# Row statistics of the last layer: one bn_stats instruction over two interleaved rows

## The chip, the cores and the metric

The kernel runs on one core of one Trainium2 chip. A core has five engines with instruction streams of their own: PE (TensorE, matrix products), DVE (VectorE), ACT (ScalarE), POOL (GpSimd) and SP (SyncE, here only DMA issues). They meet through semaphores. The metric is the device time of one execution in microseconds; the median of three timed executions is used. A separate execution was recorded by the hardware profiler, and all rows below are from that one.

## The reference

A gated graph network with four layers on 50000 nodes of 128 features, and a layer norm at the end. The edges are sorted by destination, and each node has a loop edge.

```python
for l in range(4):
    m = x @ weight[l]
    agg = segment_sum(m[src], dst, num_segments=n_nodes)
    x = gru_cell(agg, x, w_ih, w_hh, b_ih, b_hh)
y = x_in + (x + x_in)          # two residuals of the input rows
mean = y.mean(axis=-1); var = y.var(axis=-1)
out = (y - mean) / sqrt(var + 1e-5)
```

## The kernel before

Nodes are cut into 100 blocks of 500 (`NB`), a block being 125 partitions times 4 rows (`RPP`) of 128 features. Every layer runs over the 100 blocks: the first ten (`opening`) and the last ten are written out, those between run in a hardware loop whose body holds ten steps (`UNROLL`). Buffers rotate over 5 blocks (`RING`). Here *turn* means five blocks.

The order of instructions on each engine is written by hand, and nothing is scheduled by a planner. In a step of block b, DVE does `r_times_hn`, `new_state` of block b-1, `n_argument`, `aggregate` of block b+2 (tile `aggT`), then in the last layer `remainder` and `row_stats` of block b-2 (tiles `y_rows`, `bn`), then `difference`, `low_part` of block b+2 (tile `a_lo`; it reads `aggT` and `a_hi`, both in SBUF) and `product` (L1417). PE forms the gate products of the block and the edge sums of block b+2. ACT does the gates, the roundings and the final scaling `normalise`.

POOL does in its step b: `split_h` of block b+3 (tile `h_lo`, from `hT` and `h_hi`, both in SBUF), once per turn `root` (tile `rstd`, a power of minus one half), and three indirect DMAs that gather the edges' rows for block b+5 (`gather`, L683).

The layer norm of the last layer works by turns. For each of a block's four rows `bn_stats` leaves six numbers: count, mean and sum of squared deviations of the elements at even places, and the same for the odd places. `moments` (three instructions) and `squared_difference` (one) put the halves of five blocks together, `variance` makes `veps`; POOL's `root` makes `rstd` of it, `shift` makes `nmr`, and ACT scales the rows by `rstd` and `nmr`. In the step where `variance` is done, `moments` stands between `row_stats` and `difference`, and `squared_difference` behind `difference`. `root` follows one step later on POOL, and `shift` two steps later on DVE, behind `r_times_hn`.

Of the kernel before, what the change touches and what calls it, by code (L numbers as in the profile page):

```python
# [9 lines left out]
ALU = mybir.AluOpType  # L10
# [4 lines left out]
D = 128  # L15
ROWS = 125
SIXTEENTHS = 112
RPP = 4
# [13 lines left out]
RING = 5  # L32
UNROLL = 10
# [42 lines left out]
def build(nc, x, src, dst, weight, w_ih, w_hh, b_ih, b_hh, out):  # L76
# [26 lines left out]
    with ctx:  # L103
        def sb(name, shape, dt=F32):
            return ctx.enter_context(nc.sbuf_tensor(name, shape, dt))
# [4 lines left out]
        def sem(name):  # L110
            return ctx.enter_context(nc.semaphore(name))
# [100 lines left out]
        tmp_a, tmp_b, tmp_c = three(new_flat, 0), three(new_flat, 1), three(y_flat, 0)  # L212
        key_i = three(y_flat, 1).bitcast(I32)
        wide_a, wide_b, wide_c = new_flat[:, 0:EC], new_flat[:, EC:2 * EC], y_flat[:, 0:EC]
        bn = sb("bn", [ROWS, UNROLL, RPP, 6])
        mv = sb("mv", [ROWS, UNROLL, RPP, 4])
        veps = sb("veps", [ROWS, UNROLL, RPP])
        rstd = sb("rstd", [ROWS, UNROLL, RPP])
        nmr = sb("nmr", [ROWS, UNROLL, RPP])
# [110 lines left out]
        s_o = sem("rows_ready")  # L330
        s_y = sem("residual_added")
        s_bn = sem("row_stats")
        s_mv = sem("row_moments")
        s_eps = sem("variance_plus_eps")
        s_rstd = sem("rstd_made")
        s_nmr = sem("shift_made")
# [888 lines left out]
        def _(dve):  # L1225
# [212 lines left out]
            def row_stats(b, u):  # L1438

                dve.wait_ge(s_y, b + 1)  # L1440
                for k in range(RPP):
                    last = v.bn_stats(bn[:, u, k, :], y_rows[:, u, k * D:(k + 1) * D])  # L1442
                last.then_inc(s_bn, 1)

            def moments(s, k, blocks_done):
                dve.wait_ge(s_bn, blocks_done)
                v.tensor_tensor(mv[:, s, :, 0], bn[:, s, :, 1], bn[:, s, :, 4], ALU.add)
                v.scalar_tensor_tensor(mv[:, s, :, 1], bn[:, s, :, 2], D * EPS, bn[:, s, :, 5], ALU.add, ALU.add)
                v.tensor_tensor(mv[:, s, :, 2], bn[:, s, :, 1], bn[:, s, :, 4], ALU.subtract).then_inc(s_mv, 1)

            def squared_difference(s, k):
                dve.wait_ge(s_mv, 2 * k + 1)
                v.scalar_tensor_tensor(mv[:, s, :, 3], mv[:, s, :, 2], 0.25, mv[:, s, :, 2],
                                       ALU.mult, ALU.mult).then_inc(s_mv, 1)

            def variance(s, k):

                dve.wait_ge(s_mv, 2 * k + 2)
                v.scalar_tensor_tensor(veps[:, s, :], mv[:, s, :, 1], 1.0 / D, mv[:, s, :, 3],
                                       ALU.mult, ALU.add).then_inc(s_eps, 1)  # L1460

            def shift(s, k):

                dve.wait_ge(s_rstd, k + 1)
                v.scalar_tensor_tensor(nmr[:, s, :], mv[:, s, :, 0], -0.5, rstd[:, s, :],  # L1465
                                       ALU.mult, ALU.mult).then_inc(s_nmr, 1)

            def fast_path():
                for l in range(L):
# [14 lines left out]
                    def step(i, u, first, last):  # L1484
                        b = UNROLL * i + u
                        if first:
                            if l == 0:
                                select(1)
                            first_aggregate(l, 0, l == 0)
                            first_low_part(l, 0)  # L1490
                            first_aggregate(l, 1, l == 0)
                            first_low_part(l, 1)
                            first_aggregate(l, 2, l == 0)
                            first_low_part(l, 2)
                            if l == 0:
                                for c in range(2, RAMP):
                                    select(c)

                        added = final and exists_before(i, u, ROWLAG)
                        half = half_done(i, u, RING + ROWLAG) if final else None  # L1500
                        shifted = half_done(i, u, OUTLAG) if final else None
                        ramp = isinstance(i, int) and i == 0 and u < RAMP
                        if last:
                            renew(*after(i, u, -1))
                        if ramp and u:
                            renew(*after(i, u, -1))
                        if ramp and u == 3:
                            aggregate(l, 4, 4)
                        r_times_hn(l, b, u)
                        if shifted:  # L1510
                            shift(*shifted)
                        if not ramp and not last:
                            renew(*after(i, u, -1))
                        n_argument(l, b, u)
                        if ramp and u == 3:
                            low_part(l, 4, 4)
                        summed = after(i, u, 1 if ramp else 2)[:2] if exists(i, u, 2) else None
                        if summed and not (ramp and u == 3):
                            aggregate(l, *summed)
                        if added and not ramp:  # L1520
                            remainder(*after(i, u, -ROWLAG))
                            row_stats(*after(i, u, -ROWLAG)[:2])
                        if half:
                            moments(*half, RING * (half[1] + 1))
                        if l == 0 and exists(i, u, RAMP) and not ramp:
                            select(after(i, u, RAMP)[0])
                        difference(l, b, u)
                        if half:
                            squared_difference(*half)
                        if not opening(i) and exists(i, u, 3) and not final:  # L1530
                            low_gathered(l, *after(i, u, 3)[:2])
                        coming = on_from(l, i, u, PRE)
                        coming = coming if coming and halved(coming[0]) else None
                        if coming and not ramp and not last:
                            low_h(*coming[:3])
                        if summed and not (ramp and u == 3):
                            low_part(l, *summed)
                        if ramp and u == 3:
                            aggregate(l, 5, 5)
                        product(l, b, u)  # L1540
                        if coming and ramp:
                            low_h(*coming[:3])
                        if half:
                            variance(*half)
                        if ramp and u == 3:
                            low_part(l, 5, 5)
                        if opening(i) and not unsplit(l, b + 3):
                            low_gathered(l, *after(i, u, 3)[:2])
                        if added and ramp:
                            remainder(*after(i, u, -ROWLAG))  # L1550
                            row_stats(*after(i, u, -ROWLAG)[:2])
                        if l == 0 and ramp:
                            select(RAMP + u)
                        if last:
                            renew(b, u, i)
                            if coming:
                                low_h(*coming[:3])
                            if not final:
                                dve.wait_ge(s_pO, (l + 1) * NB)
                                dve.wait_ge(s_store[u % RING], 32 * (TURNS * (l + 1) - 1))  # L1560
                                v.tensor_copy(o_rows[:, u % RING, 2 * D:RPP * D],
                                              pH[0:ROWS, 2 * D:RPP * D]).then_inc(s_ohalf, 1)

                    blocks(dve, step)
                    if final:
# [8 lines left out]

                        ahead = slice(RING, UNROLL - LATE), TURNS - 1
                        late = slice(UNROLL - LATE, UNROLL), TURNS
                        moments(*ahead, NB - LATE)
                        squared_difference(*ahead)
                        variance(*ahead)
                        for k in range(LATE, 0, -1):  # L1580
                            remainder(NB - k, UNROLL - k, GROUPS - 1)
                            row_stats(NB - k, UNROLL - k)
                        shift(*ahead)
                        moments(*late, NB)
                        squared_difference(*late)
                        variance(*late)
                        for k in range(RING, LATE, -1):
                            last_rows(k)
                        shift(*late)
# [3 lines left out]
            def general_path():  # L1593
                dve.wait_ge(s_zero, 9)
                v.memset(pA[:, 0:SELW], 0.0).then_inc(s_clear, 1)
                for l in range(L):
# [25 lines left out]
                    def one(b, first):  # L1622
# [7 lines left out]
                        if l == L - 1:  # L1630
                            residual(b, 0, 1, b + 2)
                            row_stats(b, 0)
                            one_row = slice(0, 1), b
                            moments(*one_row, b + 1)
                            for work in (squared_difference, variance, shift):
                                work(*one_row)

                    one_by_one(dve, one)

# [31 lines left out]
```

## Time and profile before

| | us |
|---|---|
| timed executions | 2329.54, 2330.25, 2333.68 |
| their median | 2330.25 |
| span of the profiled execution, first to last instruction | 2327.4 |
| DVE busy in the profiled execution | 2175.6 (93%) |
| PE busy | 2229.5 (96%) |
| ACT busy | 1842.3 (79%) |
| POOL busy | 1719.4 (74%) |

No device time of the profiled execution itself is given, only its span; the median of the timed ones is 2.85 us above that span, for what lies ahead of the first instruction and behind the last. The last layer's row statistics run from 1746.2 us to 2314.1 us of the span, about a quarter of it.

### The profile page before, as it was taken

The page shows a single profiled execution, that of the slowest core. Times are in us where ns is not written, and L with a number is a line of the kernel's source. Part 1 is how long each engine was busy: PE and PEld are TensorE (multiplying, and loading weights), DVE is VectorE, ACT ScalarE, POOL GpSimd, SP SyncE. Part 2 cuts the span into 40 slices and gives each one's busy share as a digit, 9 for nine tenths or more (in the row PEclk, how much of TensorE's full clock was granted, in tenths as well). Part 3 has the DMA queues.
Part 4 walks back from the last instruction along what each step waited for, and adds up shares of the span by engine and source line. Part 5 has one row for each costly group of instructions (what it writes and reads, how often), then busy time and mean ns, then how long its engine had stood idle before and what let it go on. Part 6 is the DMA issues. An engine that isn't in the chain of part 4 may idle for free.

```text
span 2327.4 us, 49180 instructions
## 1 busy us (share of the span) xinstructions
PE 2229.5 (96%) x11728; PEld 1898.3 (82%) x11728; DVE 2175.6 (93%) x4211; ACT 1842.3 (79%) x3483; POOL 1719.4 (74%) x1654
## 2 busy tenths in 40 slices
PE   3999999999999999999999999999989999999996
PEld 2888888888878888888878888888877888888885
DVE  7899999999879999999969999999969999999998
ACT  1688888888768888888857888888856888888886
POOL 3877777777487777777558777777748888888884
PEclk7999999999999999999999999999999999999998
DMA  2455555555545555555545555555544555555554
GB/s 58 120 155 160 158 160 161 158 160 160 157 131 173 171 173 172 174 172 173 166 127 172 172 171 172 173 174 171 174 130 122 159 156 155 155 155 154 155 155 118
DMA packets 277064, 362.45 MB, mean 156 GB/s; under 512 B 107754, under 2 KB 186586, under 8 KB 276980
## 3 DMA queue, kind: packets, MB, share of 16 engines
q1 hardware_dynamic: 238118, 309.12, 43.5%
q0 software_dynamic: 38784, 52.30, 9.7%
q8 instruction: 32, 0.52, 0.1%
q14 instruction: 52, 0.43, 0.1%
q10 hardware_dynamic: 78, 0.08, 0.0%
HBM read 208.71 MB, written 179.20 MB: 167 GB/s over the span
## 4 chain that ended last, share of the span: by engine, by line
PE 66%; DVE 18%; issue 10%; ACT 2%; DMA 2%; POOL 1%; DVEq 1%; SPq 0%; ACTq 0%; POOLq 0%
PE pZ L847 17%; PE pR L847 8%; PE pHN L847 8%; PE pA L835 8%; PE pO L929 5%; PE pIN L847 4%; PE pA L847 4%; DVE bn L1442 3%; PE pR L891 3%; PE pR L888 3%; PE pR L889 3%; DVE diff L1411 3%; DVE aggT L1381 3%; DVE y_rows L1435 2%; PE pH L786 2%
## 5 line engine op out<-in xcount | busy, mean ns | idle before, releaser
L683 POOL DMA_INDIRECT gath<-state,idx x900 | 931.4, 1035 | 264.6 <-issue 255.8
L660 POOL TENSOR_TENSOR h_lo<-hT,h_hi 128x500 fp32r<-128x500 f32 (+1 forms) x400 | 375.8, 940 | 200.5 <-ACT h_hi L1050 149.7
L683 POOL DMA_INDIRECT gath<-in_x_dram,idx x300 | 321.9, 1073 | 101.8 <-issue 68.7
L1080 ACT ACTIVATE rg<-pR,bsum 128x500 f32<-128x500 f32 x400 | 269.7, 674 | 112.2 <-PE pR L891 100.2
L1400 DVE SCALAR_TENSOR_TENSOR narg<-pHN,bhh,rg 128x500 f32<-128x500 f32 x400 | 292.3, 731 | 44.9 <-ACT rg L1080 44.1
L1372 DVE TENSOR_TENSOR a_lo<-aggT,a_hi 128x500 fp32r<-128x500 f32 x396 | 271.5, 686 | 0.3
L1062 ACT CAST sel<-sel 128x504 fp32r (+1 forms) x400 | 245.9, 615 | 31.6 <-DVE flag_i L1356 29.5
L1417 DVE TENSOR_TENSOR diff<-pZ,diff 128x500 f32<-128x500 f32 x400 | 267.7, 669 | 0.8
L1381 DVE TENSOR_TENSOR aggT<-pA,hT 128x500 f32<-128x500 f32 x396 | 263.8, 666 | 1.7 <-PE pA L835 1.6
L1088 ACT ACTIVATE pZ<-pZ,bsum 128x500 f32<-128x500 f32 x400 | 256.1, 640 | 0.0
L1067 ACT CAST a_hi<-aggT 128x500 fp32r<-128x500 f32 x396 | 235.6, 595 | 6.5 <-DVE aggT L1381 6.5
L1084 ACT ACTIVATE pIN<-narg,bih 128x500 f32<-128x500 f32 x200 | 136.5, 682 | 126.7 <-DVE narg L1407 119.2
L1084 ACT ACTIVATE pA<-narg,bih 128x500 f32<-128x500 f32 x200 | 136.4, 682 | 121.4 <-DVE narg L1407 115.4
L929 PEld LDWEIGHTS pO<-ident,newT 128*125 128x125 f32 x1388 | 202.8, 187 | 30.7 <-issue 3.1
L929 PE MATMUL pO<-ident,newT 128*125 128x128 f32 x1388 | 208.8, 273 | 0.3 <-DVE newT L1426 0.2
L847 PE MATMUL pZ<-a_hi,wf_hi 128*128 128x500 f32 x400 | 181.0, 452 | 14.5 <-DVE diff L1417 11.5
L835 PE MATMUL pA<-sel,g_lo 128*128 128x168 f32 x810 | 194.7, 275 | 0.0
L835 PE MATMUL pA<-sel,g_hi 128*128 128x168 f32 x810 | 186.2, 264 | 4.1 <-DVE g_lo L1360 4.1
L847 PE MATMUL pR<-h_hi,whh_hi 128*128 128x500 f32 x400 | 189.9, 475 | 0.0
L1050 ACT CAST h_hi<-hT 128x500 fp32r<-128x500 f32 x300 | 179.9, 600 | 0.0
L1112 ACT ACTIVATE o_rows<-y_rows,nmr,rstd 125x128 f32<-125x128 f32 x364 | 159.2, 486 | 19.0 <-DVE nmr L1465 19.0
L1094 ACT COPY o_rows<-pO 125x512 f32<-125x512 f32 x297 | 174.1, 586 | 0.0
(211 smaller groups left out, 6384.1 us busy)
## 6 DMA issues: line engine op xcount, KB each, us to landing
columns<-newT SPq DMA_DIRECT2D x300, 250.0 KB, 2.3
hT<-columns SPq DMA_DIRECT2D x300, 250.0 KB, 2.7
state<-o_rows SPq DMA_DIRECT2D x300, 224.0 KB
x_rows<-in_x_dram SPq DMA_DIRECT2D x200, 224.0 KB
out_dram<-o_rows SPq DMA_DIRECT2D x91, 224.0 KB
gath<-state,idx POOLq DMA_INDIRECT x900, 2.4
state<-o_rows SPq DMA_DIRECT2D x297, 26.0 KB
idx<-edge_src SPq DMA_DIRECT2D x395, 1.5 KB
```

The source lines that it names most:

```text
L660: nc.gpsimd.tensor_tensor(part_of(h_lo, u)[:, cols], hT[:, u % RING, cols], part_of(h_hi, u)[:, cols].bitcast(F32), ALU.subtract).then_inc ...
L683: pool.indirect_dma_start(out=gath[:, u % RING, j, :], out_offset=None, in_=states[l], in_offset=bass.IndirectOffsetOnAxis(ap=idx[:, u % R ...
L835: last = nc.tensor.matmul(to, rows, cols, start=begins, stop=ends)
L847: last = nc.tensor.matmul(bank, w, xx, start=begins and k == 0, stop=ends and k == len(passes) - 1)
L929: last = nc.tensor.transpose(bank[0:ROWS, k * D:(k + 1) * D], newT[:, u % RING, k * CP:k * CP + ROWS], ident[:, :])
L1080: nc.scalar.activation(rg[:, :], pR[:, 0:COLS], ACT.Sigmoid, bias=bsum[:, 0:1]).then_inc(s_r, 1)
L1084: nc.scalar.activation(n_bank(u), narg[:, :], ACT.Tanh, bias=bih[:, 2:3]).then_inc(s_n, 1)
L1088: nc.scalar.activation(pZ[:, 0:COLS], pZ[:, 0:COLS], ACT.Sigmoid, bias=bsum[:, 1:2]).then_inc(s_z, 1)
L1372: v.tensor_tensor(by_rows(a_lo[:, u % RING, :]), sums_of if summed else by_rows(aggT[:, :]), by_rows(a_hi[:, u % RING, :].bitcast(F32)), A ...
L1381: v.tensor_tensor(by_rows(aggT[:, :]), sums_of, by_rows(hT[:, u % RING, :]), ALU.add).then_inc(s_agg, 1)
L1400: v.scalar_tensor_tensor(narg[:, :], pHN[:, 0:COLS], bhh[:, 2:3], rg[:, :], ALU.add, ALU.mult).then_inc(s_t1, 1)
L1417: v.tensor_tensor(diff[:, :], pZ[:, 0:COLS], diff[:, :], ALU.mult).then_inc(s_e, 1)
```

## The change

`bn_stats` treats the elements at even and at odd places apart. The change feeds it two rows in turn: element 0 of the first row, element 0 of the second, element 1 of the first, and so on. Its two groups of three numbers are then count, mean and sum of squared deviations of two whole rows. A block takes two instructions of 256 elements where it took four of 128. `bn` holds three numbers per row, and `moments`, `squared_difference`, the tile `mv` and the semaphore `s_mv` go away. `variance` is one `tensor_scalar` from `bn`, and `shift` reads the mean from `bn`.

```diff
-                for k in range(RPP):
-                    last = v.bn_stats(bn[:, u, k, :], y_rows[:, u, k * D:(k + 1) * D])
+                for r in range(0, RPP, 2):
+                    pair = y_rows[:, u, r * D:(r + 2) * D].rearrange("p (k d) -> p d k", k=2)
+                    last = v.bn_stats(bn[:, u, r:r + 2, :].rearrange("p k c -> p (k c)"), pair)
                 last.then_inc(s_bn, 1)
...
-            def moments(s, k, blocks_done):
-                dve.wait_ge(s_bn, blocks_done)
-                v.tensor_tensor(mv[:, s, :, 0], bn[:, s, :, 1], bn[:, s, :, 4], ALU.add)
-                v.scalar_tensor_tensor(mv[:, s, :, 1], bn[:, s, :, 2], D * EPS, bn[:, s, :, 5], ALU.add, ALU.add)
-                v.tensor_tensor(mv[:, s, :, 2], bn[:, s, :, 1], bn[:, s, :, 4], ALU.subtract).then_inc(s_mv, 1)
...
-            def squared_difference(s, k):
-                dve.wait_ge(s_mv, 2 * k + 1)
-                v.scalar_tensor_tensor(mv[:, s, :, 3], mv[:, s, :, 2], 0.25, mv[:, s, :, 2],
-                                       ALU.mult, ALU.mult).then_inc(s_mv, 1)
...
-                dve.wait_ge(s_mv, 2 * k + 2)
-                v.scalar_tensor_tensor(veps[:, s, :], mv[:, s, :, 1], 1.0 / D, mv[:, s, :, 3],
-                                       ALU.mult, ALU.add).then_inc(s_eps, 1)
+                dve.wait_ge(s_bn, blocks_done)
+                v.tensor_scalar(veps[:, s, :], bn[:, s, :, 2], 1.0 / D, EPS, ALU.mult, ALU.add).then_inc(s_eps, 1)
...
-                v.scalar_tensor_tensor(nmr[:, s, :], mv[:, s, :, 0], -0.5, rstd[:, s, :],
+                v.scalar_tensor_tensor(nmr[:, s, :], bn[:, s, :, 1], -1.0, rstd[:, s, :],
                                        ALU.mult, ALU.mult).then_inc(s_nmr, 1)
```

DVE's stream before, in the loop of the last layer, at the step of a turn that makes the variance (`bn` to `mv` to `veps`):

```order
1109 L1435 SCALAR_TENSOR_TENSOR y_rows<-x_rows,pO 125x512
1110 L1440 REGISTER_ALU
1111 L1442 BN_STATS bn<-y_rows 125x6 x4
1112 L1446 ISA
1113 L1447 TENSOR_TENSOR mv<-bn 125x20
1114 L1448 SCALAR_TENSOR_TENSOR mv<-bn 125x20
1115 L1449 TENSOR_TENSOR mv<-bn 125x20
1116 L1411 TENSOR_TENSOR diff<-hT,pIN 128x500
1117 L1452 ISA
1118 L1453 SCALAR_TENSOR_TENSOR mv<-mv 125x20
1119 L1372 TENSOR_TENSOR a_lo<-aggT,a_hi 128x500
1120 L1417 TENSOR_TENSOR diff<-pZ,diff 128x500
```

The variance follows there at once, as row 1122, `veps<-mv`. The same place in DVE's stream of the changed kernel:

```order
1105 L1433 SCALAR_TENSOR_TENSOR y_rows<-x_rows,pO 125x512
1106 L1438 REGISTER_ALU
1107 L1441 BN_STATS bn<-y_rows 125x6 x2
1108 L1409 TENSOR_TENSOR diff<-hT,pIN 128x500
1109 L1370 TENSOR_TENSOR a_lo<-aggT,a_hi 128x500
1110 L1415 TENSOR_TENSOR diff<-pZ,diff 128x500
1111 L1446 ISA
1112 L1447 TENSOR_SCALAR veps<-bn 125x20
```

Four instructions are gone from the step, and nothing else has moved; in the other four steps of a turn only the count of `bn` differs. At the end of DVE's work, behind the last step, the changed kernel has:

```order
1296 L1447 TENSOR_SCALAR veps<-bn 125x12
1297 L1433 SCALAR_TENSOR_TENSOR y_rows<-x_rows,pO 125x512
1298 L1441 BN_STATS bn<-y_rows 125x6 x2
1299 L1433 SCALAR_TENSOR_TENSOR y_rows<-x_rows,pH 125x512
1300 L1441 BN_STATS bn<-y_rows 125x6 x2
1301 L1452 SCALAR_TENSOR_TENSOR nmr<-bn,rstd 125x12
1302 L1447 TENSOR_SCALAR veps<-bn 125x8
1303 L1555 TENSOR_SCALAR y_rows<-y_rows,rstd,nmr 125x128 x6
```

Before, each of these two `veps` had the four `mv` instructions ahead of it. The streams of PE, ACT, POOL and SP are the same in both kernels but for line numbers.

## Rows read from the trace of the kernel before

**Rows 1.** Last layer, 40 us: busy PE, PEld, DVE, ACT, POOL; clock, DMA share, GB/s

```profile
2000.00:2040.00 40.00, 38.98 (x195) 32.16 (x195) 39.76 (x95) 34.14 (x71) 34.11 (x31) 1.00 0.55 154
```

**Rows 2.** DVE's timeline, variance step: start, duration, line, tiles

```profile
2007.88 0.87 DVE L1442 BATCH_NORM_STATS2 bn<-y_rows 125x6 f32<-125x128 f32 x4
2008.67 0.19 DVE L1447 TENSOR_TENSOR mv<-bn 125x20 f32<-125x20 f32 x1
...
2008.98 0.67 DVE L1411 TENSOR_TENSOR diff<-hT,pA 128x500 f32<-128x500 f32 x1
2009.56 0.19 DVE L1453 SCALAR_TENSOR_TENSOR mv<-mv 125x20 f32<-125x20 f32 x1
2009.67 0.67 DVE L1372 TENSOR_TENSOR a_lo<-aggT,a_hi 128x500 fp32r<-128x500 f32 x1
2010.26 0.67 DVE L1417 TENSOR_TENSOR diff<-pZ,diff 128x500 f32<-128x500 f32 x1
2010.85 0.18 DVE L1459 SCALAR_TENSOR_TENSOR veps<-mv 125x20 f32<-125x20 f32 x1
```

**Rows 3.** DVE's timeline, two and three steps later

```profile
2017.25 0.18 DVE L1465 SCALAR_TENSOR_TENSOR nmr<-mv,rstd 125x20 f32<-125x20 f32 x1
...
2021.18 0.67 DVE L1372 TENSOR_TENSOR a_lo<-aggT,a_hi 128x500 fp32r<-128x500 f32 x1
2021.77 0.67 DVE L1417 TENSOR_TENSOR diff<-pZ,diff 128x500 f32<-128x500 f32 x1
...
2027.42 0.67 DVE L1417 TENSOR_TENSOR diff<-pZ,diff 128x500 f32<-128x500 f32 x1
```

**Rows 4.** POOL's timeline over the same turn

```profile
2012.57 3.57 POOL L666 TENSOR_TENSOR rstd<-veps,mhalf 125x20 f32<-125x20 f32 x1
...
2020.02 1.27 POOL L660 TENSOR_TENSOR h_lo<-hT,h_hi 128x500 fp32r<-128x500 f32 x1
2021.45 1.29 POOL L683 DMA_INDIRECT gath<-state,idx  x1 [0.16 <-issue]
...
2038.11 1.00 POOL L683 DMA_INDIRECT gath<-state,idx  x1 [0.30 <-issue]
...
2041.46 3.57 POOL L666 TENSOR_TENSOR rstd<-veps,mhalf 125x20 f32<-125x20 f32 x1
```

**Rows 5.** What POOL waited for, 1800 to 2300 us: total, times, longest

```profile
POOL gath L683 <- issue: 65.1, 252, 0.3
POOL h_lo L660 <- DVE diff L1417: 1.8, 1, 1.8
```

**Rows 6.** POOL's timeline, the first and the eighteenth root

```profile
1781.30 3.59 POOL L666 TENSOR_TENSOR rstd<-veps,mhalf 125x20 f32<-125x20 f32 x1
...
2272.65 3.58 POOL L666 TENSOR_TENSOR rstd<-veps,mhalf 125x20 f32<-125x20 f32 x1
```

**Rows 7.** Timeline of DVE and POOL, end of the last layer's opening

```profile
1788.77 1.27 POOL L660 TENSOR_TENSOR h_lo<-hT,h_hi 128x500 fp32r<-128x500 f32 x1
1788.87 1.72 DVE L1372 TENSOR_TENSOR a_lo<-aggT,a_hi 128x500 fp32r<-128x500 f32 x1
...
1790.51 0.67 DVE L1417 TENSOR_TENSOR diff<-pZ,diff 128x500 f32<-128x500 f32 x1
```

**Rows 8.** Timeline of DVE and POOL in the first layer

```profile
115.21 2.22 DVE L1372 TENSOR_TENSOR a_lo<-aggT,a_hi 128x500 fp32r<-128x500 f32 x1
...
115.59 1.29 POOL L660 TENSOR_TENSOR h_lo<-hT,h_hi 128x500 fp32r<-128x500 f32 x1
...
117.35 0.67 DVE L1417 TENSOR_TENSOR diff<-pZ,diff 128x500 f32<-128x500 f32 x1
```

**Rows 9.** DVE groups in the setup: busy us, mean ns, idle before

```profile
L1240 DVE CAST cand<-sel 125x25 f32<-125x25 int32 x1 | 0.2, 191 | 6.1 <-DMA sel<-in_dst_dram 6.1
...
L1241 DVE CAST stat<-sel 125x1 f32<-125x1 int32 x1 | 0.2, 154 | 0.0
```

**Rows 10.** ACT's timeline at the end

```profile
2309.09 10.09 ACT L1121 ACTIVATE y_rows<-y_rows,nmr,rstd 125x128 f32<-125x128 f32 x26
```

More of the change, by code:

```diff
@@ L214, in build @@
         wide_a, wide_b, wide_c = new_flat[:, 0:EC], new_flat[:, EC:2 * EC], y_flat[:, 0:EC]
-        bn = sb("bn", [ROWS, UNROLL, RPP, 6])
-        mv = sb("mv", [ROWS, UNROLL, RPP, 4])
+        bn = sb("bn", [ROWS, UNROLL, RPP, 3])
         veps = sb("veps", [ROWS, UNROLL, RPP])
@@ L332, in build @@
         s_bn = sem("row_stats")
-        s_mv = sem("row_moments")
         s_eps = sem("variance_plus_eps")
@@ L1440, in row_stats, with variance @@
                 dve.wait_ge(s_y, b + 1)
-                for k in range(RPP):
-                    last = v.bn_stats(bn[:, u, k, :], y_rows[:, u, k * D:(k + 1) * D])
+                for r in range(0, RPP, 2):
+                    pair = y_rows[:, u, r * D:(r + 2) * D].rearrange("p (k d) -> p d k", k=2)
+                    last = v.bn_stats(bn[:, u, r:r + 2, :].rearrange("p k c -> p (k c)"), pair)
                 last.then_inc(s_bn, 1)
-            def moments(s, k, blocks_done):
+            def variance(s, blocks_done):
                 dve.wait_ge(s_bn, blocks_done)
-                v.tensor_tensor(mv[:, s, :, 0], bn[:, s, :, 1], bn[:, s, :, 4], ALU.add)
-                v.scalar_tensor_tensor(mv[:, s, :, 1], bn[:, s, :, 2], D * EPS, bn[:, s, :, 5], ALU.add, ALU.add)
-                v.tensor_tensor(mv[:, s, :, 2], bn[:, s, :, 1], bn[:, s, :, 4], ALU.subtract).then_inc(s_mv, 1)
-            def squared_difference(s, k):
-                dve.wait_ge(s_mv, 2 * k + 1)
-                v.scalar_tensor_tensor(mv[:, s, :, 3], mv[:, s, :, 2], 0.25, mv[:, s, :, 2],
-                                       ALU.mult, ALU.mult).then_inc(s_mv, 1)
-            def variance(s, k):
-                dve.wait_ge(s_mv, 2 * k + 2)
-                v.scalar_tensor_tensor(veps[:, s, :], mv[:, s, :, 1], 1.0 / D, mv[:, s, :, 3],
-                                       ALU.mult, ALU.add).then_inc(s_eps, 1)
+                v.tensor_scalar(veps[:, s, :], bn[:, s, :, 2], 1.0 / D, EPS, ALU.mult, ALU.add).then_inc(s_eps, 1)
             def shift(s, k):
                 dve.wait_ge(s_rstd, k + 1)
-                v.scalar_tensor_tensor(nmr[:, s, :], mv[:, s, :, 0], -0.5, rstd[:, s, :],
+                v.scalar_tensor_tensor(nmr[:, s, :], bn[:, s, :, 1], -1.0, rstd[:, s, :],
                                        ALU.mult, ALU.mult).then_inc(s_nmr, 1)
@@ L1522, in step @@
                             row_stats(*after(i, u, -ROWLAG)[:2])
-                        if half:
-                            moments(*half, RING * (half[1] + 1))
                         if l == 0 and exists(i, u, RAMP) and not ramp:
@@ L1527, in step @@
                         difference(l, b, u)
-                        if half:
-                            squared_difference(*half)
                         if not opening(i) and exists(i, u, 3) and not final:
@@ L1543, in step @@
                         if half:
-                            variance(*half)
+                            variance(half[0], RING * (half[1] + 1))
                         if ramp and u == 3:
@@ L1576, in fast_path @@
                         late = slice(UNROLL - LATE, UNROLL), TURNS
-                        moments(*ahead, NB - LATE)
-                        squared_difference(*ahead)
-                        variance(*ahead)
+                        variance(ahead[0], NB - LATE)
                         for k in range(LATE, 0, -1):
@@ L1583, in fast_path @@
                         shift(*ahead)
-                        moments(*late, NB)
-                        squared_difference(*late)
-                        variance(*late)
+                        variance(late[0], NB)
                         for k in range(RING, LATE, -1):
@@ L1633, in one @@
                             one_row = slice(0, 1), b
-                            moments(*one_row, b + 1)
-                            for work in (squared_difference, variance, shift):
-                                work(*one_row)
+                            variance(one_row[0], b + 1)
+                            shift(*one_row)
                     one_by_one(dve, one)
```

## The prediction, made before the changed kernel had run

> **What bounds the kernel now.** I read the busy times by stretch first, then the timelines of DVE and POOL over one turn, then the list of waits. Only the last layer is touched. There DVE is busy for 39.76 of 40 us and PE for 38.98 [rows 1], so DVE looks like the bound. It is not alone. In 500 us POOL waited once, 1.8 us, for anything but its own issue gaps [rows 5]: it never stands still either. Its turn is a fixed sum of gathers, `h_lo` and one `root`, 2041.46 - 2012.57 = 28.89 us [rows 4], and over 17 turns (2272.65 - 1781.30) / 17 = 28.90 us [rows 6]. Two engines that both run without a pause and keep the same period to 0.01 us must be coupled, and no semaphore wait shows it.
>
> The coupling is in the durations. At the end of the opening `a_lo` takes 1.72 us instead of 0.67: it starts 0.10 us behind POOL's `h_lo`, and the next DVE instruction starts at 1790.51, 0.47 us after `h_lo` ends (1788.77 + 1.27 = 1790.04) [rows 7]. In the steady turn the same pair meets again: `h_lo` ends at 2020.02 + 1.27 = 2021.29, and `product` starts at 2021.77, 0.48 later [rows 3, 4]. So a DVE instruction with two SBUF inputs waits, inside its own duration, for a POOL instruction with two SBUF inputs. In the other direction POOL's gather of 2021.45 takes 1.29 instead of 1.00 (the 2038.11 one): it started while that late `a_lo` was running, and went on when it was nearly through, at about 1.29 - 1.00 + 2021.45 = 2021.74 [rows 3, 4]. I conclude that POOL paces the last layer and DVE is held to it once a turn; DVE by itself is just as long, since here `a_lo` is held for only some hundredths of a us (0.59 to the next instruction, as at 2009.67) [rows 2, 3].
>
> **The change, part by part.** *Removed combination.* The three `moments` shift `difference` from 2008.67 to 2008.98, 0.31 us; `squared_difference` costs 2009.67 - 2009.56 = 0.11. Together 0.42 us of DVE a turn [rows 2]. `veps` stays, about 0.1 us, with one input in place of two: 0 to 0.1 either way, taken as 0.
>
> *Row statistics.* Four instructions of 128 elements take 2008.67 - 2007.88 = 0.79 us, 0.198 each [rows 2]. `a_lo` with 500 columns holds DVE for 2010.26 - 2009.67 = 0.59 [rows 2]. The slope is (0.59 - 0.198) / 372 = 1.05 ns a column, the fixed part 0.064. An instruction of 256 elements then takes 0.333, two take 0.67, and a block saves 0.12 to 0.13 us. That is the lower end of the price, reading at full rate. The trace has no instruction that reads two places 512 bytes apart in turn. The nearest row is a cast that reads 25 int32 words 24 words apart: 191 ns against 154 for one element, 37 / 24 = 1.54 ns an element [rows 9]. At that price a pair takes 256 x 1.54 + 64 = 458 ns, two 0.92, and a block loses 0.13. I take the full rate: 1.54 is from one instruction of 25 elements, in which a few ns of start-up weigh much, and it also writes a word per element, where `bn_stats` reads one stream and writes six numbers.
>
> The Trainium skill speaks against this choice. DVE Microarchitecture Reference, Measured stream behaviour on trn2, says that a port streams at full rate only over runs of at least two adjacent words, and gives 1.73 ns a column for one source that hops at every element. By that a pair would take 507 ns, and DVE's turn would be 0.7 us longer in place of 1.0 shorter. The same place adds that a one-source read alternating between two regions, with few writes, ran at the full rate, which is nearer to `bn_stats`. No run here shows either yet.
>
> *On DVE's own time* a turn is 5 x 0.125 + 0.42 = 1.05 us shorter. *On the path* that is hardly anything, since POOL paces. The new phase: `nmr` comes after four of the five savings and the combination, 2017.25 - 0.92 = 2016.33; `rstd` ends at 2012.57 + 3.57 = 2016.14, so `nmr` needn't wait. The `a_lo` of 2021.18 comes at 2020.13, 0.11 us behind the start of `h_lo` (2020.02), and is held until that ends: 1790.51's case again, by nearly the same 0.10 [rows 3, 4, 7]. `product` stands at 2021.77 as before. The 1.05 us saved in a turn is waited in that one `a_lo`. What is queued behind it is `product`, and behind that PE's z product; both come as late as today.
>
> From there a plain block takes 2027.42 - 2021.77 = 5.65 now [rows 3], 5.525 then. `product` three blocks on is at 2021.77 + 3 x 5.525 = 2038.35, its `a_lo` 0.59 earlier at 2037.76. POOL's gather of 2038.11 [rows 4] now starts inside that `a_lo`, 0.35 after its start; the stretched gather above went on 0.56 after its `a_lo` would have started unhindered had the port been free (2021.74 - 2021.18). So it is held for about 0.2 us, and POOL's turn grows by 0.2; bounds are 0 (no overlap) and 0.29 (the stretch of today). With 17 turns [rows 6]: +3.4 us (0 to 4.9).
>
> *Opening and end.* Up to the first `root` six blocks' statistics are done, but `h_lo` and gathers of POOL already run back to back there: 0 to 6 x 0.125 = 0.75 saved, taken as 0.4. Behind the last held `a_lo` (about 2281) POOL has little left to do, and DVE leads until ACT starts its last row of 26 scalings at 2309.09, which run without a gap for 10.09 us to the final stores [rows 10]. Five row statistics and one combination lie there: 5 x 0.125 + 0.42 = 1.05, taken as 1.0. The two later combinations lie beside ACT's run and cost nothing.
>
> Sum against the profiled span: 2327.4 + 3.4 - 0.4 - 1.0 = 2329.4. The timed median lies 2.85 above the span, so I say 2332.2.
>
> **Rivals.** *A, the interleaved read is slow.* At 1.54 ns DVE's own turn is 28.90 + 5 x 0.13 - 0.42 = 29.13, and DVE becomes the pacer: 0.23 x 17 = +4, plus up to 0.29 a turn for meetings with POOL at new places, +5: 2334 to 2339. By the rule of the skill above the whole would be some 12 us, 2342. For it: the cast's row. Against it: one stream, hardly any writes. This ends slower.
>
> *B, `a_lo` wins the race.* Once the turn is 0.2 longer, `rstd` ends at 2016.34 in the old phase, `nmr` waits for it and `a_lo` starts some 3.8 us later, at 2020.17, with `h_lo` at 2020.22: a near tie. If `a_lo` went first, `h_lo` would wait some 0.5 us; the next block's pair has the same spacing (5.52 against 5.53 us on POOL) and would cost 0.5 more, and the one after would hold `a_lo` for 1 us. Then a turn is 30 us or a little over, 17 x 1.1 to 1.4 = +19 to +24: about 2352. Against it: in the first layer an `a_lo` that started 0.38 us ahead of `h_lo` was held until `h_lo`'s end all the same (115.59 + 1.29 + 0.47 = 117.35) [rows 8].
>
> *C, no meeting is left.* If `a_lo` and gathers never overlap, POOL's turn is 28.90 - 0.29 = 28.61: -4.9, and with opening and end -6.3, so 2324. Against it: a DVE that is faster than POOL must run into it once a turn, and a held `a_lo` always ends into the gather behind `h_lo`.
>
> *D, POOL doesn't pace.* If DVE alone set the time, 17 x 1.05 + 1.4 = -19: 2311. Against it stand the lengthened `a_lo` and POOL's unbroken row.
>
> **Numbers.** My forecast (POOL paces, DVE's saving is waited away) 0.52, spanning 2328.8 to 2333.7; A 0.29; B 0.08; C 0.07; D 0.04. No more than 0.2% (4.7 us) can be told from no change. The forecast lies inside that but for 0.03 above; of A, 0.06 is inside and 0.23 above; C and D are faster. That gives same 0.55, slower 0.34, faster 0.11. The range 2327 to 2343 holds the forecast and A, and leaves out B, C and D.
>
> **What would show it.** In the profile after: two `bn_stats` in 0.67 us a block (A: 0.9 or more); a turn from `root` to `root` between 28.9 and 29.2; one `a_lo` a turn lasting about 1.7 us beside `h_lo`, at the variance's second step after; a gather three blocks on of about 1.2 us; ACT and PE without new waits. I am wrong if the turn falls under 28.8 (C, D), if `bn_stats` of a pair is over 0.4 us (A), or if `h_lo` is stretched beyond 1.3 us (B).

## The result and the profile after

The changed kernel takes 2335.13 us against 2331.24 (medians of 17 runs each); the ratio is 1.0016, 95% interval 1.0009 to 1.0022, so 2.1 to 5.1 us are lost. The forecast was 2332.2, 1.95 above the median then known; its sum was +2.0 us.

The profiled execution took 2335.57 us, with a span of 2333.8. The busy times of its page and the windows view of 40 us of the last layer, as in [rows 1]:

```profile
PE 2226.0 (95%) x11728; PEld 1897.2 (81%) x11728; DVE 2178.6 (93%) x3927; ACT 1843.6 (79%) x3483; POOL 1722.6 (74%) x1654
...
2000.00:2040.00 40.00, 39.07 (x196) 32.47 (x195) 39.76 (x73) 34.36 (x70) 34.30 (x30) 1.00 0.53 154
```

DVE runs 73 instructions in the stretch where it ran 95, and is busy for the same 39.76 us. By busy time nothing was saved. Below, an instruction is called *held* when its row is longer than its kind usually is, because it waits inside its own duration. DVE's timeline over a turn, for [rows 2, 3]:

```profile
2012.37 0.77 DVE L1441 BATCH_NORM_STATS2 bn<-y_rows 125x6 f32<-125x256 f32 x2
2013.06 0.66 DVE L1409 TENSOR_TENSOR diff<-hT,pA 128x500 f32<-128x500 f32 x1
...
2014.81 0.34 DVE L1447 TENSOR_SCALAR veps<-bn 125x20 f32<-125x20 f32 x1
2014.89 0.73 DVE L1398 SCALAR_TENSOR_TENSOR narg<-pHN,bhh,rg 128x500 f32<-128x500 f32 x1
...
2021.12 0.18 DVE L1452 SCALAR_TENSOR_TENSOR nmr<-bn,rstd 125x20 f32<-125x20 f32 x1
...
2024.97 1.82 DVE L1370 TENSOR_TENSOR a_lo<-aggT,a_hi 128x500 fp32r<-128x500 f32 x1
2026.71 0.67 DVE L1415 TENSOR_TENSOR diff<-pZ,diff 128x500 f32<-128x500 f32 x1
...
2042.79 0.67 DVE L1370 TENSOR_TENSOR a_lo<-aggT,a_hi 128x500 fp32r<-128x500 f32 x1
2043.37 0.67 DVE L1415 TENSOR_TENSOR diff<-pZ,diff 128x500 f32<-128x500 f32 x1
```

And POOL's, for [rows 4, 6], with the first and the eighteenth `root` at the ends:

```profile
1784.13 3.60 POOL L664 TENSOR_TENSOR rstd<-veps,mhalf 125x20 f32<-125x20 f32 x1
...
2017.52 3.57 POOL L664 TENSOR_TENSOR rstd<-veps,mhalf 125x20 f32<-125x20 f32 x1
...
2024.96 1.28 POOL L658 TENSOR_TENSOR h_lo<-hT,h_hi 128x500 fp32r<-128x500 f32 x1
2026.40 1.28 POOL L681 DMA_INDIRECT gath<-state,idx  x1 [0.16 <-ACT h_hi L1048]
...
2043.02 1.30 POOL L681 DMA_INDIRECT gath<-state,idx  x1 [0.31 <-issue]
...
2280.10 3.57 POOL L664 TENSOR_TENSOR rstd<-veps,mhalf 125x20 f32<-125x20 f32 x1
```

What DVE saved is waited in one row: the `a_lo` of 2024.97 is 1.15 us longer than the one of 2042.79. That is the saving of a turn, 5 x 0.10 + 0.42 = 0.92 us, and the 0.27 us by which POOL's turn has grown, to within 0.04. This `a_lo` started beside `h_lo`, and `product` follows at 2026.71, 0.47 us after `h_lo` ends (2024.96 + 1.28 = 2026.24). What the kernel lost stands in another: the gather of 2043.02 takes 1.30 where its neighbours take 1.00. It started 0.23 us behind the `a_lo` of the variance step. POOL's turn is (2280.10 - 1784.13) / 17 = 29.17 us, against 28.90 [rows 6]: +0.27 a turn, +4.6 in 17.

POOL still hardly waits for another engine. From 1800 to 2200 us its list of waits has only these two rows, and the first is its own gap between gathers:

```profile
POOL gath L681 <- issue: 52.4, 200, 0.3
POOL gath L681 <- ACT h_hi L1048: 1.0, 6, 0.2
```

The list of what PE waited for shows a wait that I had not foreseen: the prediction named "ACT and PE without new waits" as a sign. Both rows are from 1800 to 2200 us of the span, the first of the kernel before:

```profile
PE pZ L847 <- DVE diff L1417: 6.3, 14, 0.5
```

```profile
PE pZ L845 <- DVE diff L1415: 13.0, 13, 1.1
```

### The profile page after: what moved, and what is told of

It is laid out like the page before. It is cut to its first block, busy times and chain, and to the rows that moved or that the text cites. A ratio compares the mean times of both kernels' runs of the same rounds, so it can differ in the third digit from the quotient of the medians.

```text
span 2333.8 us, 48864 instructions
## 1 busy us (share of the span) xinstructions
PE 2226.0 (95%) x11728; PEld 1897.2 (81%) x11728; DVE 2178.6 (93%) x3927; ACT 1843.6 (79%) x3483; POOL 1722.6 (74%) x1654
## 4 chain that ended last, share of the span: by engine, by line
PE 66%; DVE 15%; issue 10%; ACT 4%; POOL 2%; DMA 1%; DVEq 1%; ACTq 0%; POOLq 0%; SPq 0%
PE pZ L845 17%; PE pR L845 8%; PE pHN L845 8%; PE pA L833 8%; PE pO L927 5%; PE pIN L845 4%; PE pA L845 4%; PE pR L886 3%; PE pR L889 3%; PE pR L887 3%; DVE bn L1441 2%; DVE diff L1409 2%; DVE aggT L1379 2%; POOL gath L681 2%; DVE y_rows L1433 2%
## 5 line engine op out<-in xcount | busy, mean ns | idle before, releaser
L1370 DVE TENSOR_TENSOR a_lo<-aggT,a_hi 128x500 fp32r<-128x500 f32 x396 | 293.6, 741 | 0.2
```

The costliest lines, as they stand in the source:

```text
L1370: v.tensor_tensor(by_rows(a_lo[:, u % RING, :]), sums_of if summed else by_rows(aggT[:, :]), by_rows(a_hi[:, u % RING, :].bitcast(F32)), A ...
```

## The experiments

Every time below is a median, and every ratio is against runs of the kernel before on the same chip. Turns are taken from the first and the eighteenth `root`, as above.

**The alternating read.** One line of the changed kernel, so that the elements are read in the order of memory:

```diff
-  pair = y_rows[:, u, r * D:(r + 2) * D].rearrange("p (k d) -> p d k", k=2)
+  pair = y_rows[:, u, r * D:(r + 2) * D]
```

> The changed kernel, but each bn_stats reads its 256 elements in the order of memory, not alternating between two rows (its statistics then mix two rows; everything else stands). Theory (POOL paces, and the added time is a gather held by a_lo once a turn): where the elements lie doesn't matter. A pair takes 0.69 us as in the changed kernel, the turn stays at 29.17 us, and the time is that of the changed kernel, 2335 (2333 to 2337). Rival (the alternating read costs, on DVE itself or by taking memory access from POOL's gathers): a pair gets shorter than 0.66 us or the gathers lose their stretch, the turn falls to 28.9 or less, and the time is 2331 or less.

It took 2332.85 us, ratio 1.0009 (1.0000 to 1.0018). Neither expectation holds as written: the turn is (2277.51 - 1782.78) / 17 = 29.10, 0.07 less than in the changed kernel and 0.20 more than before. Timelines of DVE and POOL of this run:

```profile
2016.12 0.75 DVE L1441 BATCH_NORM_STATS2 bn<-y_rows 125x6 f32<-125x256 f32 x2
...
2041.14 1.23 POOL L681 DMA_INDIRECT gath<-state,idx  x1 [0.30 <-issue]
```

From the start of a block's `bn_stats` to the next operation there are now 0.67 us (medians 0.344 and 0.326 of 79 blocks); in the changed kernel 0.69 (0.354 and 0.336). The alternation costs 0.010 us an instruction, 0.02 a block. The held `a_lo` of a turn and the one that holds the gather lie three blocks apart, so the second comes 3 x 0.02 us earlier, and the gather behind it goes on as much earlier: 1.23 in place of 1.30. So the read is nearly free on DVE, and its small price returns threefold in POOL's turn. Most of the loss over the kernel before is not in it: 0.20 of the 0.27 us a turn are left. This rests on the turns; the times alone (1.0009 against 1.0016, with intervals that overlap) can't tell the two kernels apart.

**Idle work added.** The changed kernel with four instructions of the old combination's size at their old places:

```diff
+  v.tensor_tensor(mv[:, s, :, 0], bn[:, s, :, 1], bn[:, s, :, 2], ALU.add)
+  v.scalar_tensor_tensor(mv[:, s, :, 1], bn[:, s, :, 2], D * EPS, bn[:, s, :, 1], ALU.add, ALU.add)
+  v.tensor_tensor(mv[:, s, :, 2], bn[:, s, :, 1], bn[:, s, :, 2], ALU.subtract).then_inc(s_mv, 1)
   difference(l, b, u)
+  v.scalar_tensor_tensor(mv[:, s, :, 3], mv[:, s, :, 2], 0.25, mv[:, s, :, 2], ALU.mult, ALU.mult)
```

> The changed kernel with four instructions of the old combination's size put back at their old places, working on values that nobody reads. DVE has 0.42 us more to do in each turn. Theory: DVE waits 1.15 us a turn in one a_lo, so the added 0.42 only shortens that wait to about 0.75 less 0.2 (0.5 us over a plain a_lo). But the three instructions ahead of difference move the a_lo of the variance step 0.31 us back against POOL, behind the start of the gather that it held by 0.27 us. That stretch goes away, the turn falls from 29.17 to 28.90, and the kernel with more work is faster by 17 x 0.27 = 4.6 us: 2330 to 2331, the time of before. Rival (time follows DVE's work): 19 x 0.42 = 8 us slower than the changed kernel, 2343.

2331.96 us, ratio 1.0001 (0.9992 to 1.0010): the kernel with more work is not slower than the changed one, and can't be told from the kernel before. But the turn was not 28.90 throughout. Thirteen of 17 turns lie at 28.83 to 28.93, four at 29.56 to 29.59. Timelines of DVE and POOL, a long turn and the short one after it:

```profile
1838.94 0.19 DVE L1454 SCALAR_TENSOR_TENSOR mv<-mv 125x20 f32<-125x20 f32 x1
1839.05 0.67 DVE L1372 TENSOR_TENSOR a_lo<-aggT,a_hi 128x500 fp32r<-128x500 f32 x1
...
1868.48 0.19 DVE L1454 SCALAR_TENSOR_TENSOR mv<-mv 125x20 f32<-125x20 f32 x1
1868.59 0.67 DVE L1372 TENSOR_TENSOR a_lo<-aggT,a_hi 128x500 fp32r<-128x500 f32 x1
```

```profile
1838.95 1.64 POOL L683 DMA_INDIRECT gath<-state,idx  x1 [0.30 <-issue]
...
1868.44 1.00 POOL L683 DMA_INDIRECT gath<-state,idx  x1 [0.31 <-issue]
```

The fourth idle instruction has two SBUF inputs as well, and stands directly ahead of `a_lo`. A gather that starts 0.01 us behind it is held through both, 0.64 us; one that starts 0.04 ahead of it is not held at all. I had counted the 0.31 us ahead of `difference` and overlooked this one. The profiled execution, at 2334.44 us, is the longest of the eleven of this kernel; how many long turns the shorter ones had was not recorded.

**The same with harmless instructions.** Five with one input each, all ahead of `difference`:

```diff
+  for c in range(5):
+      v.tensor_scalar(mv[:, s, :, c], bn[:, s, :, 2], 1.0 / D, EPS, ALU.mult, ALU.add)
   difference(l, b, u)
```

> The changed kernel with five idle instructions with one input each (the variance's own form, 0.08 us apiece, results not read) ahead of difference in the variance step, and none with two SBUF inputs near a_lo. DVE has 0.40 us more to do in a turn, as with the idle combination. Theory (the added time is the gather held by that step's a_lo): a_lo starts 0.40 us later against POOL, the gather (which started 0.24 us behind it) now starts 0.16 us ahead of it and runs its plain 1.00 us in every turn: turn 28.90 throughout, 17 x 0.27 = 4.6 us faster than the changed kernel, about 2330.5. Rival (an engine with more to do is later): 19 x 0.40 = 7.6 us slower, 2343.

2330.96 us, ratio 0.9999 (0.9990 to 1.0008), 4.2 below the changed kernel's median. The turn is (2275.07 - 1782.90) / 17 = 28.95, in every turn between 28.90 and 28.99, and so 0.05 above the 28.90 that were expected. Timelines of DVE and POOL:

```profile
1837.56 0.67 DVE L1371 TENSOR_TENSOR a_lo<-aggT,a_hi 128x500 fp32r<-128x500 f32 x1
...
2040.20 0.67 DVE L1371 TENSOR_TENSOR a_lo<-aggT,a_hi 128x500 fp32r<-128x500 f32 x1
```

```profile
1837.46 1.00 POOL L682 DMA_INDIRECT gath<-state,idx  x1 [0.30 <-issue]
...
2040.07 1.00 POOL L682 DMA_INDIRECT gath<-state,idx  x1 [0.30 <-issue]
```

The gather of 2040.07 is 0.13 us ahead of `a_lo`, and free. So is the one of 1837.46, 0.10 ahead. In the run with the idle combination the gather of 1838.95 also starts 0.10 ahead of its `a_lo` (1839.05) and is held, so the small instruction between them makes the difference. More work on DVE made the kernel faster: what it changed is where `a_lo` stands against the gather.

**One half of the change alone.** The kernel before, four `bn_stats` a block, without the combination:

```diff
-  v.scalar_tensor_tensor(veps[:, s, :], mv[:, s, :, 1], 1.0 / D, mv[:, s, :, 3], ALU.mult, ALU.add).then_inc(s_eps, 1)
+  v.tensor_scalar(veps[:, s, :], bn[:, s, :, 2], 2.0 / D, EPS, ALU.mult, ALU.add).then_inc(s_eps, 1)
```

`moments` and `squared_difference` are gone too, and `shift` reads the mean from `bn`, as in the changed kernel.

> The kernel before with its four bn_stats of 128 elements a block, but without the combination: variance and mean are taken from the even elements alone (the odd halves are left out of the statistics). DVE has 0.42 us less to do in a turn. Theory: it is waited in the a_lo held by h_lo, about 0.45 us over a plain one. Blocks keep 5.65 us, so that the a_lo three blocks on lies about 0.3 us further back against POOL than in the changed kernel, past the gather's start, and nothing is stretched: turn 28.90, loop as before, and only the end is 0.4 us shorter: 2330 to 2331.5. So each half of the change alone costs nothing, and only the two together do. Rival (time follows DVE's work): 19 x 0.42 = 8 us faster, 2323. Rival (the combination's removal is what costs): 2335.

2330.11 us, ratio 1.0000 (0.9991 to 1.0009); the turn is (2272.87 - 1781.61) / 17 = 28.90. DVE's timeline, the held `a_lo` and two that are not held, and the gather beside the last:

```profile
2020.94 1.12 DVE L1370 TENSOR_TENSOR a_lo<-aggT,a_hi 128x500 fp32r<-128x500 f32 x1
2027.04 0.67 DVE L1370 TENSOR_TENSOR a_lo<-aggT,a_hi 128x500 fp32r<-128x500 f32 x1
...
2038.35 0.68 DVE L1370 TENSOR_TENSOR a_lo<-aggT,a_hi 128x500 fp32r<-128x500 f32 x1
```

```profile
2038.32 1.00 POOL L681 DMA_INDIRECT gath<-state,idx  x1 [0.31 <-issue]
```

The 0.42 us of the combination are waited there (1.12 - 0.67 = 0.45), and no second gather is held. Removing it is free and worth nothing. It is free by very little: the gather that the changed kernel holds starts 0.03 us ahead of `a_lo` here, and between 0.01 and 0.04 us ahead of it in each of the 17 turns.

**What excludes what.** The changed kernel, with the n gate in PSUM in place of `aggT` as one of `a_lo`'s inputs in the last layer's loop (of the line, only its inputs are shown):

```diff
-  by_rows(aggT[:, :]), by_rows(a_hi[:, u % RING, :].bitcast(F32)), ALU.subtract)
+  by_rows(n_bank(u) if stand_in else aggT[:, :]), by_rows(a_hi[:, u % RING, :].bitcast(F32)), ALU.subtract)
```

> The changed kernel, but in the last layer's loop a_lo reads the n gate in PSUM in place of aggT in SBUF (the low parts of the sums are then wrong; number, shape and order of the instructions stand). Theory (a DVE instruction with two SBUF inputs and POOL's h_lo exclude each other, and hold gathers): no a_lo is longer than 0.7 us, no gather in the last layer longer than 1.05, POOL's turn falls to the sum of its own instructions, 29.17 - 0.27 - 0.27 = 28.63, and DVE waits for rstd in nmr instead, openly. 19 x 0.54 = 10 us less than the changed kernel: 2325 (2323 to 2328). Rival (the hold comes from writing or from any traffic of the two engines, not from the second SBUF input): a_lo is still held for about 1.1 us once a turn, and the time stays at 2333 to 2337.

2322.45 us, ratio 0.9965 (0.9951 to 0.9979). The turn is (2267.10 - 1780.34) / 17 = 28.63, the sum that was written down. The time is 0.55 us below the range that was expected; why is open, since the turns give 17 x 0.54 = 9.2 us of the gain over the changed kernel, and the rest lies outside of them. Groups of DVE by form, 1800 to 2260 us (busy, mean ns of one, idle before), of this run and of the changed kernel:

```profile
L1370 DVE TENSOR_TENSOR a_lo<-pA,a_hi 128x500 fp32r<-128x500 f32 x41 | 27.5, 671 | 0.0
L1370 DVE TENSOR_TENSOR a_lo<-pIN,a_hi 128x500 fp32r<-128x500 f32 x40 | 26.9, 672 | 0.0
L1452 DVE SCALAR_TENSOR_TENSOR nmr<-bn,rstd 125x20 f32<-125x20 f32 x16 | 2.9, 179 | 8.0 <-POOL rstd L664 8.0
```

```profile
L1370 DVE TENSOR_TENSOR a_lo<-aggT,a_hi 128x500 fp32r<-128x500 f32 x79 | 71.1, 900 | 0.0
L1452 DVE SCALAR_TENSOR_TENSOR nmr<-bn,rstd 125x20 f32<-125x20 f32 x16 | 2.9, 180 | 0.0
```

With one SBUF input `a_lo` is never held, holds no gather, and DVE's surplus shows as an open wait for `rstd`: 8.0 us in 16 turns, 0.5 a turn.

**POOL relieved.** In the last layer, for every fifth block, DVE makes the second half of `h_lo`, as it does in the layers between for all blocks. PE waits for that half as well (not shown). The same edit in the changed kernel and in the kernel before:

```diff
+  def shared(l, b, u):
+      return l == L - 1 and u % RING == 0 and not (isinstance(b, int) and b == 0)
...
-  cols = slice(0, COLS if whole or not halved(l) else HALF)
+  cols = slice(0, COLS if whole or not (halved(l) or shared(l, b, u)) else HALF)
...
-  coming = coming if coming and halved(coming[0]) else None
+  coming = coming if coming and (halved(coming[0]) or shared(*coming[:3])) else None
```

> The changed kernel with POOL relieved: of every fifth block (0, 5, 10, ... but for block 0) of the last layer DVE makes the second half of h_lo, in the variance step, as it does in the layers between for every block; POOL's instruction of that block shrinks from 1.27 to about 0.70 us. Theory (POOL paces): POOL's turn 28.63 + 0.27 - 0.55 = 28.35, DVE's own 28.02 + 0.34 = 28.36; the turn is 28.35 to 28.45, (29.17 - 28.4) x 18.5 = 14 us faster than the changed kernel: 2321 (2318 to 2325), faster than both. Rival (DVE, the busier engine on the page, or PE bounds the layer): DVE gets 0.34 us more work a turn, 6 us slower, 2341.

> The kernel before with the same half h_lo of every fifth block moved to DVE. Theory: there DVE's own turn is 28.89, so that it becomes the pacer at 28.89 + 0.34 = 29.23 with some holds beside it, up to 0.3: (0.33 to 0.65) x 18.5 = 6 to 12 us slower than before, 2337 to 2343. Against the changed kernel with the same move this is 16 to 22 us: only with POOL relieved does the change give back what it saves on DVE. Rival (the change's saving on DVE is not there or is lost elsewhere): both relieved kernels have the same time.

The changed kernel with it takes 2320.31 us, ratio 0.9952 (0.9939 to 0.9966), turn (2265.21 - 1783.23) / 17 = 28.35; the kernel before with it takes 2337.67, ratio 1.0029 (1.0019 to 1.0039), turn (2277.85 - 1781.07) / 17 = 29.22. DVE and POOL in the first, and what POOL waited for in the second, 1800 to 2200 us:

```profile
2006.99 0.41 DVE L1369 TENSOR_TENSOR h_lo<-hT,h_hi 128x250 fp32r<-128x250 f32 x1
...
2018.61 0.76 DVE L1376 TENSOR_TENSOR a_lo<-aggT,a_hi 128x500 fp32r<-128x500 f32 x1
```

```profile
2004.48 0.74 POOL L662 TENSOR_TENSOR h_lo<-hT,h_hi 128x250 fp32r<-128x250 f32 x1
```

```profile
POOL h_lo L664 <- DVE diff L1423: 13.1, 13, 1.0
```

In the first the two engines are level: the held `a_lo` takes 0.76 us, so only 0.09 is waited in this turn. In the second POOL waits for DVE, 1.0 us a turn. Between the two the change is worth 29.22 - 28.35 = 0.87 us a turn and 17.4 us in all. DVE's saving is real; without the relief POOL doesn't let it show.

**The same work moved at another step.** As in the changed kernel with relief, but with `u % RING == 3`.

> The changed kernel with the same move for the blocks 3, 8, 13, ... instead: the same work leaves POOL and comes to DVE, but three steps later in the turn. Theory (the time hangs on where a_lo meets gathers and h_lo): stepping a turn through with the intervals of the changed kernel, h_lo holding a_lo to 0.47 us behind its end and a_lo holding gathers to 0.545 behind its start, three gathers are held by 0.2 to 0.47 us instead of one by 0.27, and POOL's turn comes to 29.5: 6 us slower than the changed kernel, about 2341 (2335 to 2346). Rival (only the sum of work counts): the same time as with blocks 0, 5, 10, ..., 2321.

2338.94 us, ratio 1.0037 (1.0023 to 1.0051), turn (2284.26 - 1782.60) / 17 = 29.51. Timelines of POOL and DVE:

```profile
2001.99 0.63 POOL L662 TENSOR_TENSOR h_lo<-hT,h_hi 128x250 fp32r<-128x250 f32 x1
...
2004.10 1.12 POOL L685 DMA_INDIRECT gath<-state,idx  x1 [0.31 <-issue]
...
2009.30 1.49 POOL L685 DMA_INDIRECT gath<-state,idx  x1 [0.31 <-issue]
...
2014.86 1.47 POOL L685 DMA_INDIRECT gath<-state,idx  x1 [0.30 <-issue]
```

```profile
2003.68 0.67 DVE L1376 TENSOR_TENSOR a_lo<-aggT,a_hi 128x500 fp32r<-128x500 f32 x1
2009.24 0.68 DVE L1376 TENSOR_TENSOR a_lo<-aggT,a_hi 128x500 fp32r<-128x500 f32 x1
2014.79 0.67 DVE L1376 TENSOR_TENSOR a_lo<-aggT,a_hi 128x500 fp32r<-128x500 f32 x1
```

Three gathers are held. Each ends 1.00 us plus 0.54 to 0.55 behind the start of the `a_lo` that it met: 2009.24 + 0.545 + 1.00 = 2010.79, and the row gives 2009.30 + 1.49 = 2010.79. POOL has less to do than in the changed kernel and a turn that is 0.34 longer.

## Why the prediction held, step by step

- **POOL paces, and DVE's saving is waited in one `a_lo` a turn.** Shown: the held `a_lo` grows with what is saved (0.67 us before, 1.12 without the combination, 1.82 with both halves); the wait vanishes when `a_lo` reads one SBUF input, and turns into time when POOL is relieved.
- **Removed combination, 0.42 us a turn.** Right, and all of it waited. `variance` holds DVE for 0.08 us, not 0.10; I had taken 0.
- **Row statistics at full rate, two in 0.67 us.** Measured 0.69; read in order 0.67. So a block saves 0.10, not 0.12 to 0.13. Rival A's 1.54 ns an element is out. The Trainium skill's 1.73 ns a column (Vector Engine (DVE) Microarchitecture Reference, Measured stream behaviour on trn2) does not hold for this read. The exception that it adds, measured there with regions 16 KiB apart and one word written for two read, holds here at 512 bytes to within 0.010 us an instruction: 0.354 and 0.336 us against 0.344 and 0.326 in order.
- **A gather held by 0.2 us a turn.** The place was right, the size was not: 0.27. The term hangs on three block intervals, and the pair's 0.02 us a block that I had too little makes 3 x 0.02 = 0.06 to 0.07 of it, as the read in order gave back. The loop's term is +4.6, not +3.4; inside the bounds of 0 to 4.9.
- **`nmr` needn't wait for `rstd`.** Wrong by a little. Since POOL's turn is longer, the phase moves until `rstd` ends at 2017.52 + 3.57 = 2021.09 and `nmr` starts at 2021.12: from the operation ahead of it to `nmr` there are 0.687 us (median of 16) where 0.646 are usual. That is the phase that rival B described, with `a_lo` and `h_lo` in a near tie: in the 17 turns `a_lo` starts between 0.01 us ahead of `h_lo` and 0.06 behind it. `h_lo` went first each time, so the price of rival B was not paid. That was not luck: no `a_lo` in the ten profiles that started up to 0.68 us ahead of such an `h_lo` went first (see the last section).
- **`product` and PE's z product come as late as today.** PE's wait for it doubles, from 6.3 to 13.0 us in 400, about 1.0 a turn. It costs nothing here: POOL's turn is the sum of its own rows, 28.63 and two holds of 0.27, with no wait for PE in it. But the sign "PE without new waits" failed.
- **Opening -0.4.** The first `root` came 2.8 us later, but POOL's `h_lo` at the layer's start, ahead of the first row statistics, was already 3.05 later (1743.59 against 1740.54), in layers that the change doesn't touch. From there to the first `root` it is 40.54 us against 40.76: -0.2. In the ten profiles of this study, with either form of statistics, it lies between 39.9 and 41.5, so this term is below what one profile can tell.
- **End -1.0.** From the eighteenth `root` to the end of the span: 2333.8 - 2280.1 = 53.7 us against 2327.4 - 2272.65 = 54.75, so -1.05. In the six other profiles with the new row statistics it lies between 52.7 and 54.5, so one profile can't confirm this term to better than about a microsecond, and the close agreement is in part luck.

Loop, opening and end make 4.6 - 0.2 - 1.05 = +3.35 us, and the medians say +3.9. The forecast's sum was +2.0, and most of what it lacks is the hold of 0.27 in place of 0.2. The 2.85 us between span and median do not only lie outside the span, as said ahead of the prediction: each execution whose span is known takes about 1.8 us more than it (here 2335.57 - 2333.8), and the other 1.0 is that the profiled execution before was faster than the median.

The time alone would not have settled it. 2335.13 lies above 2333.7, where the forecast's own span ended, and inside rival A's 2334 to 2339. What speaks for the forecast are the rows: a `bn_stats` instruction of 0.345 us, a turn of 29.17 paced by POOL, and the held gather three blocks on.

Rivals C and D needed POOL not to pace or the meetings to go away; the first is contradicted by the relieved kernels, the second is what `a_lo` from PSUM shows, and it took another operand to get there.

## What to carry to other kernels

When two engines show the same period to a hundredth of a microsecond and neither lists a wait, look at the durations of single rows: a row that is longer than its kind is a wait without a name. Relieve the engine that paces and shorten the one that looks full in the same step: together, the change and half an `h_lo` on DVE are worth 10.7 us (2320.31 against 2331.04), while the change alone loses 3.9 and the half `h_lo` alone 6.6 (2337.67 against 2331.04). Where two engines hold each other by where they meet, a saving can move a meeting, so work out the new phase, and try the same change with some idle work beside it before it is called bad.

## What the runs showed of the hardware

- A POOL gather that starts behind an `a_lo` of 128 x 500 elements with two SBUF inputs (0.06 to 0.42 us behind in the rows above) goes on 0.54 to 0.55 us behind that start (2042.79 + 0.545 + 1.00 = 2044.33 against 2043.02 + 1.30 = 2044.32). One that starts 0.13 ahead is not touched. With one input in PSUM neither happens. The Trainium skill (SBUF — State Buffer, Who interferes with whom) says that a DVE instruction with two SBUF inputs contends with a POOL instruction that reads SBUF; the runs agree: `h_lo` and the gathers, whose index tile `idx` lies in SBUF, both meet `a_lo`, and neither does once one of its inputs is in PSUM.
- A small instruction counts as well: 125 x 20 elements with two SBUF inputs, directly ahead of `a_lo`, lengthened the hold of a gather to 0.64 us. The gather started 0.10 us ahead of `a_lo`, where without such an instruction it took its plain 1.00 us.
- `h_lo` goes first against an `a_lo` that starts beside it or shortly ahead. In the ten profiles 52 `a_lo` of 500 columns started 0 to 0.68 us ahead of an `h_lo` of 500 columns (the one of [rows 8] among them), and each took 1.67 to 2.30 us; the ten that started 0.81 to 0.98 us ahead took 0.67 or 0.68. The Trainium skill says in the same place (SBUF — State Buffer, Who interferes with whom) that the order of issue decides; the rows give starts and not times of issue, so they neither confirm nor exclude it.
- `bn_stats` over 256 elements holds DVE for 0.335 us in order of memory and for 0.345 alternating between two rows 512 bytes apart.
